# A later wait for a buffer copy, and fewer counter resets, in the node stages of a graph network

## What was changed

The wait for the copy of the finished rows (`s_nx`) moves from the top of `norm2` to the place where x2buf is written again. In the third node stage the loop of DVE turns after four rounds in place of two, and its counter is reset at each turn of the loop, no longer in each round. In the second and fourth node stages the loop takes two rounds a turn in place of one, with one reset. ACT's and PE's programs are unchanged.

```diff
--- before.py
+++ after.py
@@ -2190,15 +2190,18 @@
                 if a:
                     together(first_var(c, 0), first_var(c + 1, 1))
                     together(first_out(c, 0), first_out(c + 1, 1))
-                own.renew()
             nodes1(0, b=False)
             nodes1(1)
-            with dve.Fori(2, NC // 2) as q:
-                nodes1(q)
+            own.renew()
+            with dve.Fori(1, NC // 4) as q:
+                nodes1(q * 2)
+                nodes1(q * 2 + 1)
+                own.renew()
             for s in range(2):
                 dve.wait_ge(s_n1, NC - 3 + s)
                 note(V.reciprocal(smb[s][3], sma[s][4]))
             nodes1(NC // 2, a=False)
+            own.renew()
             link(V.memset(ACC[:, :], 0.0))
 
             for s in range(2):
@@ -2247,7 +2250,6 @@
             def norm2(j):
                 js = bass.ds(j * U, U)
                 dve.wait_ge(s_nmm, j + 1)
-                wait(dve, s_nx, j)
                 tick(j)
                 ps = psum[:, 4, 0:U * H].rearrange("p (k c) -> p k c", k=U)
                 v = step(V.scalar_tensor_tensor(v3(n2buf, U), ps, 0.0, X[:, js, :], ALU.max, ALU.add))
@@ -2255,15 +2257,23 @@
                 need(v)
                 dve.sem_inc(s_nrd)
                 yield from norm(n2buf, sbuf_, sums[0], v3(x2buf, U), j + NC, U,
-                                free=lambda: wait(dve, s_ntp2, j))
+                                free=lambda: (wait(dve, s_ntp2, j), wait(dve, s_nx, j)))
                 dve.sem_inc(s_na2)
 
             def nodes2(i):
                 together(*([norm2(i)] if in2(i) else []), *([table3(i - 2)] if in2(i - 2) else []),
                          *([rows2(i + 2)] if in2(i + 2) else []))
+            own.renew()
+            for i in range(-2, 3):
+                nodes2(i)
+            own.renew()
+            with dve.Fori(0, (IT - 5) // 4) as q:
+                for k in range(4):
+                    nodes2(q * 4 + 3 + k)
                 own.renew()
+            for i in range(IT - 2, IT + 2):
+                nodes2(i)
             own.renew()
-            pipeline(dve, nodes2)
             dve.wait_ge(s_t3, 16 * IT)
 
             edges(2)
@@ -2347,12 +2357,14 @@
                     gamma3(c + 3, 1)
                 together(var3(c, 0), var3(c + 1, 1))
                 together(out3(c, 0), out3(c + 1, 1))
-                own.renew()
             gamma3(0, 0)
             gamma3(1, 1)
+            nodes3(0)
             own.renew()
-            with dve.Fori(0, NC // 2 - 1) as q:
-                nodes3(q)
+            with dve.Fori(0, NC // 4 - 1) as q:
+                nodes3(q * 2 + 1)
+                nodes3(q * 2 + 2)
+                own.renew()
             nodes3(NC // 2 - 1, more=False)
```

## The program it belongs to

```python
def _layernorm(x, axis=-1, eps=1e-05):
    m = jnp.mean(x, axis=axis, keepdims=True)
    v = jnp.var(x, axis=axis, keepdims=True)
    return (x - m) / jnp.sqrt(v + eps)

def _L2_gnn_ref(features, src, dst, W, b):
    ...
    msg = features[src] * ci[src][:, None]
    agg = jax.ops.segment_sum(msg, dst, num_segments=n) * cj[:, None]
    h = jnp.where(in_deg[:, None] > 0, agg, features)
    out = jax.nn.relu(h @ W.T + b)
    return out

x = _layernorm(x + _L0_gnn_ref(x, edge_weight1, src, dst), axis=-1)
x = _layernorm(x + _L1_gnn_ref(x, edge_index, edge_attr_40, edge_weight, ...), axis=-1)
x = _layernorm(x + _L2_gnn_ref(x, src, dst, L2_gnn_W, L2_gnn_b), axis=-1)
x = _layernorm(x + _L3_gnn_ref(x, edge_index, L3_gnn_W, L3_gnn_b, L3_gnn_gamma, L3_gnn_beta), axis=-1)
```

## The kernel as it stood

| | |
|---|---|
| Time, median of 3 (range) | 3795.72 us (3795.12 to 3799.6) |
| Profiled execution, its time and its span | 3797.52 us, 3795.8 us |
| Mean granted TensorE clock of the span | 0.618 of full speed |
| Third node stage: first and last start of L2231 | 2713.4 and 3021.4 us |
| Busy in 2850 to 2950 us: PE, DVE, ACT | 85.56, 74.84, 35.99 us |
| Granted clock in 2850 to 2950 us | 0.50 |

### Its profile

How to read it: one execution, slowest core, us unless ns; L and a number is a source line. 1 busy time by engine, 2 the same in 40 slices (tenths; PEclk the granted TensorE clock), 3 DMA queues, 4 the chain that set the end, 5 groups by cost and what they waited for, 6 DMA issues and landing times.

```text
span 3795.8 us, 68891 instructions
## 1 busy us (share of the span) xinstructions
PE 2238.4 (59%) x17741; PEld 1850.7 (49%) x17742; DVE 2402.1 (63%) x6724; ACT 683.1 (18%) x1680; POOL 1855.7 (49%) x1973
## 2 busy tenths in 40 slices
PE   3657899940058666776589522344588822333587
PEld 2456899940036555665355322334477711233454
DVE  6454555568877666777388845555677745556667
ACT  1310000025522111121145400000133300000043
POOL 0257776620048888888300077777200077777300
PEclk9755555555555576777799855555555555555698
DMA  3744444321167788998354211111011111111013
GB/s 104 246 121 119 118 121 107 95 61 54 54 135 132 131 153 153 162 164 134 101 183 154 95 19 19 19 19 18 14 31 29 31 22 19 19 19 19 9 29 72
DMA packets 593863, 313.58 MB, mean 83 GB/s; under 512 B 481512, under 2 KB 547095, under 8 KB 593784
## 3 DMA queue, kind: packets, MB, share of 16 engines
q1 hardware_dynamic: 499144, 266.59, 25.9%
q0 software_dynamic: 94080, 45.66, 10.8%
q10 hardware_dynamic: 560, 0.40, 0.0%
HBM read 185.76 MB, written 126.71 MB: 82 GB/s over the span
## 4 chain that ended last, share of the span: by engine, by line
DMA 12%; DVE 12%; issue 11%; PE 7%; POOL 5%; ACT 3%; DVEq 1%; POOLq 1%; ACTq 1%; SPq 0%
DMA A<-tab,idx 12%; POOL A L731 4%; PE psum L1393 2%; PE psum L1441 2%; PE psum L1472 1%; ACT A L1064 1%; DVE A L1917 1%; DVE A L1909 1%; DVE A L1906 1%; POOL idx L721 1%; ACT X L1093 1%; DVE A L2231 1%; DVE A L2320 1%; DVE A L2234 1%; DVE A L2141 1%
## 5 line engine op out<-in xcount | busy, mean ns | idle before, releaser
L731 POOL DMA_INDIRECT A<-tab,idx x1176 | 1139.5, 969 | 418.0 <-issue 281.6
L822 POOL DMA_INDIRECT agg<-ACC x392 | 613.2, 1564 | 154.2 <-issue 129.4
L1857 DVE TENSOR_TENSOR ACC<-ACC,psum 128x98 f32 (+5 forms) x1176 | 357.6, 304 | 372.7 <-PE psum L1242 188.7
L1242 PE MATMUL psum<-A 128*128 128x49 f32 x2320 | 522.6, 414 | 68.7 <-DVE A L1830 43.9
L1393 PE MATMUL psum<-A,oneh 128*128 128x48 bf16 x6960 | 346.5, 214 | 363.0 <-DVE A L1847 358.8
L1242 PEld LDWEIGHTS psum<-A 128*128 128x128 f32 x2320 | 505.6, 330 | 85.6 <-DVE A L1830 55.5
L1393 PEld LDWEIGHTS psum<-A,oneh 128*128 128x128 bf16 x6960 | 323.7, 116 | 375.7 <-issue 375.7
L721 POOL COPY idx<-gsrc 128x4 int32 (+1 forms) x294 | 59.8, 203 | 687.2 <-DMA tab<-ACC 348.7
L1390 PE MATMUL psum<-oneb,oneh 128*128 128x1 bf16 x1160 | 176.7, 179 | 356.4 <-DVE A L1847 353.6
L1390 PEld LDWEIGHTS psum<-oneb,oneh 128*128 128x128 bf16 x1160 | 137.8, 119 | 369.6 <-issue 340.0
L1833 DVE TENSOR_SCALAR oneh<-iota,relc 128x256 bf16<-128x256 f16 (+2 forms) x784 | 204.0, 328 | 101.4 <-DVE ACC L1857 61.2
(11 more groups left out here) (330 smaller groups left out, 4007.9 us busy)
## 6 DMA issues: line engine op xcount, KB each, us to landing
agg<-A SPq DMA_DIRECT2D x196, 200.0 KB
ACC<-agg SPq DMA_DIRECT2D x112, 350.0 KB, 5.2
A<-srcrow SPq DMA_DIRECT2D x49, 512.0 KB
A<-tab,idx POOLq DMA_INDIRECT x1176, 2.4
tab<-ACC SPq DMA_DIRECT2D x49, 324.0 KB, 2.2
tabh<-oneh SPq DMA_DIRECT2D x28, 504.0 KB, 2.9
A<-relrow SPq DMA_DIRECT2D x49, 256.0 KB
ACC<-tabh SPq DMA_DIRECT2D x15, 720.0 KB
```

The costliest lines, as they stand in the source:

```text
L731: pool.indirect_dma_start(to(g * Q + k), None, table[:, :], bass.IndirectOffsetOnAxis(ap=idx[:, g, k:k + 1], axis=0)).then_inc(s_ga[g * Q ...
L822: pool.indirect_dma_start(aggs[k][:, :], bass.IndirectOffsetOnAxis(ap=tgt[o][:, k:k + 1], axis=0), osum[o][:, k, 0:C1], None, compute_op=A ...
L1242: mm = pe.matmul(psum[:, 2 * g + k // 2, at:at + C0], oneh0[:, g * Q + k, tile[w]], gat[:, g * Q + k, 0:C0], start=True, stop=True)
L1857: link(V.tensor_tensor(a, a, ps, ALU.add))
```

## Expected

With the copy wait moved, DVE's round would be 5.7 us and PE the next limit, so 5.8 for 6.57 us: 0.77 us times 49 rounds, less the ends, 37 us, giving 3758 us, 8 times in 10 between 3748 and 3774.

## Timing with the edit

Run time went down by 0.77%.

The changed kernel takes 3769.72 us, median of 4 (3765.61 to 3773.72), against 3795.66 us before (3795.12 to 3799.6, 4 runs): ratio 0.9923, 95% interval 0.9911 to 0.9935. By the medians 25.9 us are gone (their quotient, 0.9932, lies inside the interval); 37 were forecast. The profiled execution has a span of 3768.7 us and a mean granted TensorE clock of 0.623 (0.618 before); in the third node stage, from 2850 to 2950 us, it is 0.50 in both kernels.

A forecast was written before the change was run, and what follows sets the result against it.

The forecast's parts named there:

- The main cause: Third node stage: DVE's wait on ACT's copy, 1.01 us a round, would go once moved to the x2buf write.
- Where the gain would lie: Only in the third node stage; in the second, DVE's 2.80 us wait for ACT swallows a shorter turn, likewise the fourth.
- The gap that would remain: Third node stage, from L1917 to the next round's first operation: 0.1 to 0.2 us of waits and register work.
- The next limit: Third node stage: PE's two flips of 1.06 us and products of 3.70 us, 5.82 us without overlap; round taken as 5.8.
- The fewer resets and turns: Resetting the counter less often: under 1 us in all; the third stage's shorter turn is part of the 0.15 us.
- The longer code: Code around the third node stage's loop gets longer; nothing was counted for it.
- The size: Third node stage: round from 6.57 to 5.8 us, 0.77 us times 49 rounds, less a few at the ends, 37 us.

## Afterwards

### Why the prediction was right in direction and too high in size

**The main cause: right.** Before the change, DVE waited some 1.01 us in nearly each of the 49 rounds of the third node stage for ACT to copy the finished rows from x2buf into X, although that wait protects only a write some 5 us later. With the wait at that write the idle time before the round's first operation fell from 1.01 to 0.46 us on average inside the loop, (0.96 + 0.37 + 0.26 + 0.26) / 4, and the round from 6.57 to 6.02 us. 0.55 us times 48 rounds is 26.4 us, beside a median time that fell by 25.9 us (3795.66 to 3769.72) and a stage that is 26.04 us shorter by POOL's rest. With the move alone the kernel was 0.42% faster (ratio 0.9958) and that rest 16.8 us shorter; with the fewer resets and longer loops alone it was not faster (0.9998).

**Where the gain would lie: right, with a reason that is only half of it.** The second node stage, from the first to the last start of DVE's line L2125, took 272.1 us before (1860.4 to 2132.5) and 272.3 after (1861.1 to 2133.4), and the fourth stage took 130.4 us for 130.6. The prediction said that a shorter turn would be swallowed by the 2.80 us for which DVE waits on ACT. That wait is there, but it ends at the second reciprocal of the round. The first one stands right behind the turn, in the kernel before:

```profile
1999.29 1.62 DVE L2168 TENSOR_TENSOR A<-A,wsm 128x672 f32<-128x672 f32 x2
2000.96 0.24 DVE L2117 RECIPROCAL A<-A 128x14 f32<-128x14 f32 x1
```

It starts 0.05 us after the work in front of it (1999.29 + 1.62 = 2000.91), so next to no idle time stood at the turn that a shorter one could save. In this stage the program does not wait for the round's last operation before it turns; in the third stage it waits for L1917, the round's last, first, which fits a turn that shows in full there. No run varied this.

**The gap that would remain: missed, and this is the step that made the gain too large.** The prediction put 0.1 to 0.2 us of waits and register work between the last operation of a round and the first of the next, an estimate from no row. The two rounds ahead of the loop, whose numbers are constants, have 0.15 us. But it is 0.26 us even inside the loop's body, and 0.96 and 0.37 us in the two rounds after the loop turns. The turn had been there before the change too, every two rounds, but every round showed the same 1.01 or 1.02 us, so no row of the old third stage showed its price. The wait covered most of it: with the wait back at the top and four rounds a turn, the two rounds after a turn had 1.04 and 1.11 us for 0.90, 0.35 us more in all, where without the wait they have 0.96 and 0.37 for 0.26, 0.81 us more. A wait that is taken away uncovers what ran in its shadow. With 0.46 us for 0.15 the DVE round is 5.56 + 0.46 = 6.02 us, as measured.

**The next limit: missed.** The prediction took PE's ring of flips (transposes) and products, 5.82 us, as the limit and a round of 5.8 us. PE was not the limit: in 31 of 41 rounds it waited for DVE's normalised rows before its second flip (10.9 us in all), and DVE's idle time before L2255, the round's first operation, was put down to its own operation in all 41. The rounds inside the loop with 0.26 us also take 5.82 us, but that is DVE's 5.56 + 0.26, the same figure by coincidence: the flips behind the round's products start at 2848.41, and DVE's L2255 only at 2849.66, 1.25 us later. PE is close, though: it was busy in 93.51 of the 100 us from 2850 to 2950 (85.56 before), and in one round of four its two flips follow each other without a wait, so more taken off DVE alone should soon meet PE (an expectation that no run tests).

**The fewer resets and turns: missed when they meet the move.** The prediction gave them under 1 us. Alone that holds: the stage was 0.7 us shorter. Together with the move they bring 26.0 - 16.8 = 9.2 us. With a reset in each of the four rounds the stage was 3.1 us longer than in the changed kernel, so 3.1 us of this are the resets. The rest, some 6 us, is the loop turning every four rounds in place of two: with a reset in each round in both, four rounds a turn made the stage 6.2 us shorter than two. The two parts do not add: while the wait on ACT's copy sets the round, most of what DVE does meanwhile costs nothing, and when the wait goes it has its full price.

**The longer code: right that four rounds cost nothing, by luck of the size.** The prediction counted nothing for it without a row to say so. At four rounds a turn the instruction transfers went from 45 to 46 packets. With eleven rounds a turn they went to 63, each turn stopped DVE for 3.5 to 3.8 us, and the kernel had lost some 4 us of the stage's gain (326.52 us of rest for 322.68) where fewer turns had promised 5 to 6 more. The Trainium skill, in "Runtime: NRT & Kernel Launch", section "Instruction fetch mechanics", says that a taken branch to a target outside the small window of loaded instructions stalls until that page is fetched. The 3.74 us of "issue" at the turn and the 17 more packets agree with it. That the loop's first instructions are fetched again is not shown beyond this, and that section's full unrolling was not tried here.

**The size.** 37 us were forecast and 25.9 came. The terms that made it too large are the gap and the turn, 0.46 us a round for 0.15; taking PE's 5.82 us for DVE's 5.7 had only put back 0.1 us of it. The measured time is still inside the stated range, near its upper end, but the range had no term for the turn, so that is in part luck.

### What to carry to other kernels

Put a wait for a buffer at the operation that overwrites it, not at the top of the round; where a row says that every round ends its idle time on such a copy, some of that time is there to be had, here 0.55 of 1.01 us a round. Before you book all of it, ask what the engine does at the loop's turn while it waits, because that gets a price once the wait is gone: here 0.70 us before the first round after a turn, and 0.10 us of it for the reset. Lengthen the loop with the move, but measure how far: four rounds a turn paid, eleven cost more than they saved.

### What the runs showed of the hardware

- A turn of DVE's loop of four rounds costs 0.70 us before the first operation of the next round (0.96 for 0.26 us) and 0.11 us before the second round's (0.37 for 0.26). A wait and a clear of the counter are 0.10 us of that; the rest was not split further. With two rounds a turn the first round after it has 0.84 us for 0.96. The Trainium skill, in "Advanced Engine Details and Errata", section "Control Flow Timing", has about 108 ns for a compare-and-branch, so by it the branch alone would be a small part, as an estimate; the trace shows only the whole turn.
- A loop body of eleven rounds costs 3.54 to 3.82 us at each turn back and 17 more instruction packets than one of four rounds, which shows none of this.
- Inside the loop's body 0.26 us pass between the end of L1917 and the start of L2255 when no other engine is waited for, and 0.15 us in the two rounds ahead of the loop, whose numbers are constants. That the 0.11 us between them are register work is likely and not shown.
